# A four-layer chain on one core: TensorE's small piece of work placed ahead of the value products in each quarter

**Trace summary.** One profiled execution on the slowest core, in us unless ns is written; L12 is line 12 of the kernel. 1 busy time (PEld: TensorE's weight loads), 2 busy tenths in 40 slices (PEclk: granted clock), 3 DMA queues, 4 the chain that ended last, 5 costly groups with the idle time before them and its releaser, 6 DMA issues.

```text
span 3253.2 us, 64128 instructions
## 1 busy us (share of the span) xinstructions
PE 2717.2 (84%) x19037; PEld 1490.0 (46%) x19038; DVE 2122.1 (65%) x5366; ACT 1945.7 (60%) x4518; POOL 2017.8 (62%) x2001
## 2 busy tenths in 40 slices
PE   1999942019999049999999999999999999999994
PEld 1333322008888025555555555555555555555552
DVE  5799985003333536777777776776777777777772
ACT  1444422006666447777777777777777777777761
POOL 0011111764445078888888888888888888888742
PEclk8999955559999569999999999999999999999995
DMA  4000015111121112222222222222222221221110
GB/s 117 1 1 0 0 52 204 52 50 56 55 58 53 36 51 68 60 60 63 53 69 60 53 64 58 63 64 56 57 66 59 61 63 51 70 62 53 53 43 7
DMA packets 163893, 180.61 MB, mean 56 GB/s; under 512 B 38128, under 2 KB 101552, under 8 KB 162352
## 3 DMA queue, kind: packets, MB, share of 16 engines
q1 hardware_dynamic: 135856, 151.22, 16.3%
q0 software_dynamic: 8192, 16.79, 1.9%
q10 hardware_dynamic: 19584, 9.44, 1.0%
HBM read 74.04 MB, written 36.18 MB: 34 GB/s over the span
## 4 chain that ended last, share of the span: by engine, by line
PE 59%; POOL 3%; issue 1%; ACT 1%; DVE 1%; DMA 0%; SPq 0%; ACTq 0%; POOLq 0%; DVEq 0%
PE a_turned L1352 15%; PE a_mixed L1364 15%; PE a_score L1342 11%; PE a_work L1314 3%; PE a_work L93 2%; PE a_work L95 2%; PE a_work L94 2%; PE tl_side L1386 2%; PE tl_side L1417 1%; PE tl_side L1423 1%; PE tl_side L1379 1%; POOL tl_got L1899 0%; DMA a_qk_sw<-a_qk 0%; POOL a_qk_lo L1889 0%; POOL a_qk L1883 0%
## 5 line engine op out<-in xcount | busy, mean ns | idle before, releaser
L1615 DVE CUSTOM_DVE_ANT_0 a_score<-a_score,a_bias 128x512 f32<-128x512 f32 x1024 | 689.1, 715 | 322.5 <-PE a_score L1342 320.7
L1492 ACT ACTIVATE a_prob<-a_score,a_neg_max 128x512 f32<-128x512 f32 x1024 | 692.0, 685 | 25.8 <-DVE a_neg_max L1615 23.7
L1352 PE MATMUL a_turned<-ident,a_prob 128*128 128x128 f32 x4096 | 560.3, 280 | 0.0
L1501 ACT ACTIVATE a_pT<-a_turned 128x512 f32<-128x512 f32 x512 | 305.8, 597 | 421.8 <-PE a_turned L1352 419.3
L1364 PE MATMUL a_mixed<-a_pT,a_v 128*64 128x512 f32 x2048 | 552.0, 618 | 1.8 <-DVE a_attT L1641 1.5
L1352 PEld LDWEIGHTS a_turned<-ident,a_prob 128*128 128x128 f32 x4096 | 439.3, 141 | 217.8 <-issue 209.3
L1889 POOL TENSOR_TENSOR a_qk_lo<-a_qk,a_qk_hi 128x512 f16<-128x512 f32 x256 | 296.8, 1160 | 239.9 <-ACT a_qk_hi L1508 237.2
L1625 DVE COPY a_pT<-a_turned 128x512 f32<-128x512 f32 x512 | 350.7, 685 | 0.7 <-PE a_turned L1352 0.7
L1880 POOL TENSOR_TENSOR a_qk<-a_qk,a_cc 128x512 f32<-128x512 f32 x256 | 326.8, 1277 | 20.2 <-DMA a_qk_sw<-a_qk 19.4
L1883 POOL TENSOR_TENSOR a_qk<-a_qk,a_qk_sw 128x512 f32<-128x512 f32 x256 | 325.4, 1271 | 20.1
L1881 POOL TENSOR_TENSOR a_qk_sw<-a_qk_sw,a_ss 128x512 f32<-128x512 f32 x256 | 326.8, 1277 | 0.0
(11 more groups left out here) (306 smaller groups left out, 6281.6 us busy)
## 6 DMA issues: line engine op xcount, KB each, us to landing
a_qk_sw<-a_qk SPq DMA_DIRECT2D x1024, 64.0 KB
a_rden_bc<-a_rden_rows SPq DMA_DIRECT2D x256, 128.0 KB
moe_rows<-moe_zero SPq DMA_DIRECT2D x9, 1024.0 KB, 12.2
moe_in<-moe_rows SPq DMA_DIRECT2D x72, 128.0 KB, 2.1
moe_results<-moe_res ACTq DMA_DIRECT2D x72, 128.0 KB, 1.9
a_rden_rows<-a_rden_T SPq DMA_DIRECT2D x512, 1.0 KB
ld_stage<-in_xT_dram SPq DMA_DIRECT2D x16, 256.0 KB, 2.9
x_rows<-x_tok SPq DMA_DIRECT2D x16, 256.0 KB, 2.3
```

Of the source, the lines that this page charges most:

```text
L1352: mm = pe.transpose(turned[h][:, c, :], prob[:, p % 2, h, c * P:(c + 1) * P], ident[:, :])
L1492: act.activation(prob[:, p % 2, h, :], score[(2 * n + h) % 3][:, :], ACT.Exp, bias=neg_max[:, p, h:h + 1], scale=-1.0, accum_out=sums[:, g ...
L1501: act.activation(pT[:, g % 2, 0, :, p * P:(p + 1) * P], turned[0][:, :, :], ACT.Copy).then_inc(pT0_done, 1)
L1615: dve.tensor_tensor_reduce(out=bank[:, :], in0=bank[:, :], in1=bias[:, 2 * g + h, j:j + S], scale=-UNSCALE, scalar=BIG, op0=ALU.add, op1=A ...
```

**Timings so far.**

| | before |
|---|---|
| median of 3 runs | 3254.18 us (3253.64 to 3255.38) |
| the profiled execution's own time | 3254.9 us |
| its span in the trace | 3253.2 us |
| PE busy | 2717.2 us, 84% |
| DVE busy | 2122.1 us, 65% |
| POOL busy | 2017.8 us, 62% |
| ACT busy | 1945.7 us, 60% |

**Task.**

```python
x = _layernorm(x + _L0_attn_ref(x, ...))   # 4 heads of 128
x = _layernorm(x + _L0_ffn_ref(x, ...))    # 8 experts, 2 per row
x = _layernorm(x + _L1_attn_ref(x, ...))   # 16 heads of 64, rope, distance bias
x = _layernorm(x + _L1_ffn_ref(x, ...))    # blocks of 16 rounded to FP4, silu-gated MLP 128-352-128

# _L1_attn_ref
scores = einsum('bhqd,bhkd->bhqk', rope(q), rope(k)) * SCALE
kb = -max(bias_p, 0.01) * log1p(max(bias_a, 0.01) * |key - query|)
attn = softmax(scores + kb)
out = einsum('bhqk,bhkd->bhqd', attn, v)   # then @ out_w.T

# _L1_ffn_ref, each operand first rounded in blocks of 16
h = silu(x @ w_gate.T) * (x @ w_up.T)
return h @ w_down.T
```

**Change tried.** In TensorE's program of the tail phase, `slot_end` (the small piece) is issued before `mix` (the value products) where it was issued after it. Nothing else differs, and the other engines' programs stay as they were.

```diff
                     if p == 3 and exists(b, g):
                         project_v(b, g)
+                    slot_end(b, QT * g + p)
                     if exists(*last):
                         mix(*last, p)
-                    slot_end(b, QT * g + p)
```

**Effect.** Run time went down by 1.3%.

The kernel with the piece ahead of the value products takes 3212.41 us (median of 4 runs, 3208.93 to 3213.69) against 3253.91 us for the kernel before in the same comparison: a ratio of 0.9868, 95% interval 0.9854 to 0.9883. That is 41.5 us less.

What follows compares the result with a forecast made beforehand. TensorE was taken to bound the tail; 0.10 us saved at seams for each of some 262 pieces made 26 us, of which about 16 us were counted on, giving 3238 us, range 3220 to 3257 us.

Steps and rivals of the forecast that it cites:

- PE bounds the tail and only seams or new waits can move the time: Tail: TensorE busy 300.00 of 300 us, instructions unchanged, so only losses between kinds of product or new waits could matter.
- Values to scores cost what values to piece did: After the change, value products followed by scores were assumed to cost what value products followed by a piece cost before.
- Projection to piece saves 0.06 us against projection to values: Seam behind a projection: 0.11 us into the values before, 0.05 us into the piece after, if like its equals.
- The 0.05 us taken for a seam between equal shapes: Loss between two 128*128 shapes, read from eight transposes followed by the output projection, 0.93 us at 0.11 us each.
- Piece to values saves 0.04 us against piece to scores: Seam behind the piece: 0.15 us into the scores before, 0.11 us into the values after.
- The price of a seam into the values: 0.11 us into the 128*64 value products, from eight output projection products followed by values, 0.99 us at 0.11 us each.
- the price of one into the scores: About 0.15 us from a piece to the scores, from transposes: four take 0.59 us, three 0.48 us, one more 0.11 us.
- The two together save 0.10 us a piece: Seams of a quarter with a piece: 0.10 us saved each, 26 us over some 262 pieces beside attention.
- the cut from 26 to 16 us: Seam saving of 26 us lowered to about 16 us because no row showed a projection followed by a piece.
- On the slower side: Unit's last quarter: later values delay ACT's copy of v and the softmax, 35 us, giving 3289 us; chance of slower 0.12.

**Why the direction was right and the size was not.**

The main cause, shown by the runs: the change saves one change of tile shape in each quarter that carries a piece. The piece is a 128\*128 product. Before, it stood between 128\*64 value products and 64\*128 scores; after, it stands behind a 128\*128 projection, whose products it simply continues. That is worth 0.15 to 0.20 us a piece at two seams, 45.2 us over 262 pieces by the timelines; the pipeline that holds them got 44.2 us shorter, and the median time of the kernel 41.5 us. With value products made 128\*128, the kernel in the old order fell to 3148.75 us and the new order then gained nothing (3150.71 us); with the 176 pieces that are gate, up or down products made 128\*64 instead, in the old order, it reached 3216.92 us. So shape, not order, is the cause.

What such a change does is seen in the start of the weight loads. At a seam between equal shapes the next weights are loaded 0.05 to 0.42 us ahead of their product in the timelines read: the load starts when the last product in front of it starts. At a seam between unequal ones it starts with its own product, within 0.03 us. The Trainium skill, page "TensorEngine Tiling (Array Packing)", section "Key Properties", says that changing the tiling mode, not just the tile, drains TensorE; this case's traces agree that such a change costs time, and put 0.093 us on the projection's side of one such seam. The Trainium skill, page "TensorE: Matmul & The Clock Gate", Part 2, says that PE pulls weight loads ahead of products in flight, where the row groups do not conflict or the load goes to a background buffer; the traces show it between products of one shape and not across a change of shape.

The runs also part what is lost ahead of a group of products from what is lost behind it. Four transposes took 0.589 us to the next start with a change of shape on both sides, 0.530 us with one behind them only (the kernel after), and 0.437 us with none (the piece put ahead of the projection); the six down products took 0.868, 0.763 (old order, value products of 128\*128) and 0.670 us. So a change behind costs 0.093 us in both, as it does behind the projections, and a change ahead 0.059 us for transposes and 0.105 us for down products. A short product in front limits the gain: behind the v projection the weights of a gate product are loaded only 0.05 us ahead, and such gate products took 0.74 us to the values where those behind a q or k projection took 0.69 us.

Point by point:

- *PE bounds the tail and only seams or new waits can move the time.* Right: 1499.68 and 1499.08 of 1500 us busy, before and after, with waits of 0.2 and 0.9 us in that stretch; over the whole tail TensorE's waits came to 54.2 and 54.8 us.
- *Values to scores cost what values to piece did.* Right: 1.01 us both.
- *Projection to piece saves 0.06 us against projection to values.* The step missed its size: 0.093 us at all three projections. The 0.05 us taken for a seam between equal shapes came from eight transposes followed by a projection (0.93 us), but that loss lies ahead of them, where they follow the 64\*128 scores: four transposes between groups of their own shape took 0.44 us, 0.11 us each, with nothing lost. With the same 0.11 us for each product, the output projection followed by a piece leaves only 0.014 us (0.894 - 8 x 0.11).
- *Piece to values saves 0.04 us against piece to scores.* It missed its size too: 0.059 to 0.102 us, 0.079 us on average (20.8 us over 262). The price of a seam into the values was taken from the output projection alone, and the price of one into the scores from the transposes alone; the gate, up and down products, 176 of the 262 pieces, were not read.
- *The two together save 0.10 us a piece, 26 us over 262 pieces, of which about 16 were counted on.* This is the step that failed. The saving measured 0.17 us a piece (45.2 us / 262) in place of 0.10 us, and the cut from 26 to 16 us rested on no row. Without the cut the sum would have been 3228 us, still above what came: both terms were too small. No row showed a projection followed by a piece, and the doubt was turned into a smaller gain alone, though the missing row could as well have shown a larger one. So the range ended at 3220 us, above the 3212.41 us measured.
- *On the slower side, values that end a piece later could delay ACT's copy of v and so the softmax, at four pieces a batch, for 3289 us.* It did not happen: from 1400 to 3200 us the scores' waits for the softmax came to 0.4 us in the kernel after.

Not shown: that the loss behind a group is the emptying of the array, and the loss ahead of one the load that was not done ahead. The runs part the two sides of a group, not these two reasons.

**What to carry to other kernels.**

Where TensorE has no idle time left, list its products in program order with their tile shapes (rows\*columns in the profile) and count the changes of shape: taking one away saved 0.15 to 0.20 us here, which had looked like busy time. Group products of one shape, or give a small product the shape of its neighbour; a small piece between two others is best put beside its equals. Read the price of a seam from start to start, for each kind of product that will stand at it.

**What the runs showed of the hardware that was not expected.**

A loss of this kind is invisible in the busy shares: in a stretch of 300 us of the kernel before PE shows 300.00 us busy, while value products of 128\*128, which share their neighbours' shape, took 104 us off its 3253 us in the same order. It shows in start-to-start times and in the weight loads, which started with their product at a change of shape and 0.05 to 0.42 us ahead of it between equal shapes. The idle time of the weight loader alone is no sign of it: 0.81 us ahead of the piece before, and 0.81 us ahead of the scores after.

The value products are two 128\*64 products side by side, of 512 columns each. They took 1.01 us to the next start between two changes of shape, and 0.91 us when a piece of their own shape followed. Issued as 128\*128 products of 256 columns one after the other, they took 0.86 to 0.89 us when a product of their own shape followed, and 0.96 us when the scores did. With one change of shape each, the two forms thus took 0.91 and 0.96 us; the narrow tiles do not look slower in themselves, and the cost seen lies at their seams.
